# Layer 1's keys and values projected during layer 0's scores, one lag step fewer in layer 0, a split last group, and a projection bias added by a matmul

**Profile.** One profiled execution on the slowest core, in us unless ns is written; L12 is line 12 of the kernel. 1 busy time (PEld: TensorE's weight loads), 2 busy tenths in 40 slices (PEclk: granted clock), 3 DMA queues, 4 the chain that ended last, 5 costly groups with the idle time before them and its releaser, 6 DMA issues.

```text
span 190.5 us, 3244 instructions; the slowest of 8 cores (184.2 to 190.5 us)
## 1 busy us (share of the span) xinstructions
PE 147.2 (77%) x1140; PEld 96.5 (51%) x1140; DVE 135.8 (71%) x300; ACT 75.9 (40%) x146; POOL 55.1 (29%) x82
## 2 busy tenths in 40 slices
PE   5679997479699798498966797979699767776512
PEld 5558775254334454356645476668486433332301
DVE  2256895976967506864979898859838998867483
ACT  2022443057368879202420003131512058789201
POOL 8031428996997697000010000100001000001010
PEclk9999999655858999859999699999979999999995
DMA  4963389910000000000000000003231200000011
GB/s 102 232 177 85 96 202 222 281 32 2 0 9 0 2 3 0 0 3 0 0 0 0 2 0 3 0 14 100 52 83 30 57 1 7 2 5 3 0 55 55
DMA packets 14194, 9.13 MB, mean 48 GB/s; under 512 B 3745, under 2 KB 13729, under 8 KB 14178
## 3 DMA queue, kind: packets, MB, share of 16 engines
q1 hardware_dynamic: 10352, 5.38, 11.6%
q10 hardware_dynamic: 3826, 3.54, 7.5%
HBM read 5.18 MB, written 0.52 MB: 30 GB/s over the span
## 4 chain that ended last, share of the span: by engine, by line
PE 35%; DVE 33%; issue 8%; DMA 8%; ACT 6%; POOL 6%; ACTq 1%; DVEq 0%; SPq 0%
PE banks L265 14%; DVE negmax L1095 9%; PE banks L231 5%; DMA nat_up<-in_L_ffn_w_up 4%; PE banks L250 4%; PE banks L323 3%; DMA w_kv<-in_L_xattn_kv_b 3%; ACT probs L751 3%; PE banks L287 2%; POOL wf L937 2%; PE banks L304 2%; DVE w_amax L1075 2%; POOL w_quantized L950 2%; DVE f L73 2%; DVE grid L74 2%
## 5 line engine op out<-in xcount | busy, mean ns | idle before, releaser
L1095 DVE TENSOR_REDUCE negmax<-banks 128x2 f32<-128x512 f32 x64 | 39.8, 682 | 7.3 <-PE banks L287 7.2
L751 ACT ACTIVATE probs<-banks 128x512 f32<-128x512 f32 x64 | 34.2, 599 | 22.6 <-PE banks L304 22.3
L265 PE MATMUL banks<-w_gu,f_qT 128*128 128x352 f32 x64 | 24.5, 543 | 4.5 <-DVEq L1152 3.0
L456 PE MATMUL banks<-ident 128*128 128x128 f16 x240 | 20.2, 244 | 2.0 <-POOL ident L966 2.0
L265 PEld LDWEIGHTS banks<-w_gu,f_qT 128*128 128x128 f32 x64 | 14.2, 227 | 13.6 <-issue 6.8
L456 PEld LDWEIGHTS banks<-ident 128*128 128x128 f16 x240 | 16.5, 111 | 6.5 <-issue 4.2
L323 PE MATMUL banks<-probs,v_aug 128*32 128x256 f32 x256 | 18.0, 400 | 1.9 <-ACT oT L781 1.0
L287 PE MATMUL banks<-k_stack,q_stack 48*128 48x256 f16 x128 | 14.2, 304 | 5.3 <-DVE negmax L1095 3.8
L304 PE MATMUL banks<-q_stack,k_stack 50*128 50x256 f16 x128 | 13.3, 298 | 6.1 <-DVE negmax L1095 4.6
L265 PE MATMUL banks<-w_dn,w_quantized 128*128 128x256 f32 x48 | 12.9, 426 | 2.8 <-ACT w_quantized L661 2.8
L905 POOL TENSOR_TENSOR rstd_Q<-var_eps_Q,minus_half 128x1 f32<-128x1 f32 (+1 forms) x3 | 1.8, 599 | 43.7 <-DVE var_eps_Q L1021 43.7
(11 more groups left out here) (132 smaller groups left out, 247.0 us busy)
## 6 DMA issues: line engine op xcount, KB each, us to landing
k_stack<-k_parts SPq DMA_DIRECT2D x24, 64.0 KB, 2.5
q_stack<-q_parts SPq DMA_DIRECT2D x13, 64.0 KB, 2.6
nat_gate<-in_L_ffn_w_down ACTq DMA_DIRECT2D x1, 704.0 KB, 11.2
nat_gate<-in_L_ffn_w_gate SPq DMA_DIRECT2D x1, 640.0 KB, 9.4
nat_up<-in_L_ffn_w_up ACTq DMA_DIRECT2D x1, 640.0 KB, 5.7
xr<-in_x SPq DMA_DIRECT2D x2, 256.0 KB, 7.2
out<-y SPq DMA_DIRECT2D x4, 128.0 KB, 1.7
w_kv<-in_L_xattn_kv_w ACTq DMA_DIRECT2D x2, 192.0 KB, 9.4
```

The source lines that it names most:

```text
L265: last = nc.tensor.matmul(dst, a(c), b(c), start=(c == chunks[0]), stop=(c == chunks[-1]))
L456: nc.tensor.matmul(bank(O_BANK)[:, 0:P], ident16[:, :], ident16[:, :], start=True, stop=True)
L751: read(nc.scalar.activation(probs[:, h % 8, :], bank_of(name), ACT.Exp, scale=SCALE), name)
L1095: read(nc.vector.tensor_reduce(negmax[l][b][:, :, j, p], bank_of(name).rearrange("p (t k) -> p t k", t=T), AX_X, ALU.max, negate=True), name)
```

**Starting point.**

| | value |
|---|---|
| time, median of 3 | 192.07 us |
| profiled execution | 192.28 us, span of its slowest core 190.5 us |
| spans of the 8 cores | 184.2 to 190.5 us |
| busy, PE / DVE / ACT / POOL | 147.2 / 135.8 / 75.9 / 55.1 us |
| chain that ended last, by engine | PE 35%, DVE 33%, issue 8%, DMA 8%, ACT 6%, POOL 6% |

**Computes.**

```python
x = x + L0_xattn(layernorm(x), ctx, q_w, q_b, kv_w, kv_b, proj_w, proj_b)   # softmax(q k' / 4) v @ proj_w + proj_b
x = x + L0_ffn(layernorm(x), w_gate, w_up, w_down)    # fp4_linear: input and weight quantized in blocks of 16
x = x + L1_xattn(layernorm(x), ctx, mask, Wq, Wkv)    # no biases, no output projection
x = x + L1_ffn(layernorm(x), ternary_weight, bias, act_scale)  # int8 input, weights -1, 0, 1
# fp4: scale = max(|block|)/6 ; value = nearest of {0, .5, 1, 1.5, 2, 3, 4, 6} * sign * scale
# L1_ffn: clip(round(x/scale), -127, 127) * scale @ (ternary - 1).T + bias
```

**Change tried.**

- The projections `k10`, `k11` and `v11` move from the FFN into steps 4 to 7 of layer 0's attention, beside `v10`, with their copies on ScalarE and VectorE; `keep_busy` at those steps goes. The load of Wkv moves ahead.
- Layer 0's lag falls from 8 to 7. The maxima of layer 1's second batch are grouped 4, 2, 2 instead of 4, 4, and the last half of its outputs uses a shared bank.
- The projection bias enters PSUM by a matmul of a row of ones with the bias; the four GpSimd additions go.
- The second weight's step moves from ScalarE to VectorE, the third weight's to behind `outputs(0, 0)`; GpSimd forms the products of the second weight before it starts the third, and computes batch 0's inverse deviation between the additions and the subtractions of the third.
- The last hidden block is quantized, transposed and multiplied in two parts, with scores of layer 1 between them, and their maxima are taken while VectorE would wait for inverse deviations.
- At the end the last batch's normalization goes token half by token half, batch 0's last linear map is finished earlier, and extra matmuls whose result nobody reads (`keep_busy`, `pass_time`) are added in the FFN and at the end.

```diff
-GROUP = (4, 4)
+
+GROUPS = {(0, 0): (4, 4), (0, 1): (4, 4), (1, 0): (4, 4), (1, 1): (4, 2, 2)}
...
+LAG = (7, 7)
 PIECES = 4
...
     need(step(vec.tensor_scalar(f1, f1, 1.5 * 2.0 ** 22, 1.5 * 2.0 ** 22, ALU.mult, ALU.max)))
+    between()
     need(step(vec.scalar_tensor_tensor(f0, f0, 1.0 - 2.0 ** -22, f1, ALU.mult, ALU.add)))
...
+                dst = bank(O_BANK)
+                if (l, b) == (1, 1) and g >= 2:
+                    if g == 2:
+                        take_bank(pe, "V")
+                    dst = bank_of("V")
+                elif G >= 2 and G % 2 == 0:
...
+                if group_due(l, n):
+                    max_t(l, *group_due(l, n))
...
                 pe.wait_ge(sem(f"o_n_ready0{b}"), T)
                 transpose32(f"OX{b}", o_n[b])
 
+            def project_bias(b):
+
+                pe.wait_ge(sem("loaded_pb"), 32)
+                pe.wait_ge(sem("ones_row_set"), 1)
+                name = f"PJ{b}"
+                take_bank(pe, name)
+                nc.tensor.matmul(bank_of(name), ones_row[:, :], pb[:, :], start=True, stop=False,
+                                 skip_group_check=True)
...
-                tokens(f"PJ{b}", yT[b], w_pj, (P, P), 0)
+                name = f"PJ{b}"
+                for t in range(T):
+                    for c in range(KC):
+                        last = nc.tensor.matmul(bank_of(name)[:, t * C:(t + 1) * C], yT[b][:, c, t * P:(t + 1) * P],
+                                                w_pj[:, c, :], start=False, stop=(c == KC - 1), skip_group_check=True)
+                filled(last, name)
...
+            def last_down(between):
+
+                name = "DN11"
+                for part, chunks in enumerate(PARTS):
+                    pe.wait_ge(sem("hq_ready1"), part + 2)
+                    transpose_part(f"H1{part}1", [hq[:, 1, c * P:(c + 1) * P] for c in chunks])
+                    between(part)
+                    wait_read(pe, f"H1{part}1")
+                    if part == 0:
+                        take_bank(pe, name)
+                    for c in chunks:
+                        last = nc.tensor.matmul(bank_of(name)[:, 0:C], hqT[:, c, P:2 * P], w_dn[:, c, :],
+                                                start=(c == 0), stop=(c == IC - 1))
+                filled(last, name)
...
+            def pass_time(name, times):
+
+                take_bank(pe, name)
+                for n in range(times):
+                    ins = nc.tensor.matmul(bank_of(name)[:, 0:P], ident16[:, :], ident16[:, :], start=True, stop=True)
+                    if n == 0:
+                        filled(ins, name)
+                read(ins, name)
...
-            for n in range(4, 8):
+            attend(0, 4)
+            pe.wait_ge(sem("loaded_kv1"), 16)
+            features("k10", w_kv1, ctxT[0], (CK, CK))
+            attend(0, 5)
+            features("k11", w_kv1, ctxT[1], (CK, CK))
+            attend(0, 6)
+            tokens("v10", ctxT[0], w_kv1, (CK, CK), C)
+            attend(0, 7)
+            tokens("v11", ctxT[1], w_kv1, (CK, CK), C)
+            for n in range(8, 10):
                 attend(0, n)
-                keep_busy(12)
-            attend(0, 8)
-            pe.wait_ge(sem("loaded_kv1"), 16)
-            tokens("v10", ctxT[0], w_kv1, (CK, CK), C)
-            for n in range(9, 13):
+                keep_busy(8)
+            for n in range(10, 13):
                 attend(0, n)
-                if n < 11:
-                    keep_busy(8)
             for n, p, k in ((13, 0, 0), (14, 0, 1), (15, 1, 0), (16, 1, 1)):
                 weight_t(0, p, k)
                 attend(0, n)
             attend(0, 17)
+            o_rows(0, 0)
             attend(0, 18)
-            o_rows(0, 0)
             attend(0, 19)
+            project_bias(0)
+            project_t(0)
             attend(0, 20)
-            project_t(0)
-            attend(0, 21)
             project(0)
-            for n in range(22, 24):
+            for n in range(21, 23):
                 attend(0, n)
             weight_t(1, 0, 0)
             weight_t(1, 0, 1)
-            attend(0, 24)
+            attend(0, 23)
             weight_t(1, 1, 0)
             weight_t(1, 1, 1)
-            attend(0, 25)
+            attend(0, 24)
...
+            keep_busy(10)
             input_t(0, 0)
+            keep_busy(8)
             gates_ups(0, 0)
+            project_bias(1)
...
             input_t(0, 1)
             gates_ups(0, 1)
-            tokens("v11", ctxT[1], w_kv1, (CK, CK), C)
             input_t(1, 1)
+            keep_busy(16)
             hidden_t(1, 0)
+            keep_busy(10)
             down(1, 0)
             gates_ups(1, 1)
-            features("k10", w_kv1, ctxT[0], (CK, CK))
             hidden_t(0, 1)
+            keep_busy(16)
             query1(0)
+            keep_busy(8)
             query1_features(0)
             down(0, 1)
-            features("k11", w_kv1, ctxT[1], (CK, CK))
-            hidden_t(1, 1)
-            down(1, 1)
+            keep_busy(24)
+            last_down(lambda n: attend(1, n))
+            pe.wait_ge(sem("o_bank_read"), 4)
             late_query(0)
-            pe.wait_ge(sem("o_bank_read"), 4)
             keep_busy(8)
+            attend(1, 2)
             late_query_features(0)
-            attend(1, 0)
+            attend(1, 3)
+            late_query(1)
             keep_busy(8)
-            late_query(1)
-            attend(1, 1)
+            attend(1, 4)
...
             o_rows(1, 0)
-            for n in range(11 + LAG[1], 18 + LAG[1]):
+            for n in range(11 + LAG[1], 17 + LAG[1]):
                 attend(1, n)
+            for t in range(T):
+                integers_t(t, 0)
+            attend(1, 17 + LAG[1])
+            for t in range(T):
+                linear(t, 0)
+            pass_time("N3", 4)
             o_rows(1, 1)
-            for b in batches:
-                for t in range(T):
-                    integers_t(t, b)
-                    linear(t, b)
+            pass_time("N4", 32)
+            for t in range(T):
+                integers_t(t, 1)
+            for t in range(T):
+                linear(t, 1)
...
+            load_max(1, 0, 0)
             wait_read(sp, "q111")
             fill_late(1, (1,), 1)
-            for b in batches:
-                for f in range(NP // GROUP[1]):
-                    load_max(1, b, f)
+            load_max(1, 0, 1)
+            for f in range(len(GROUPS[1, 1])):
+                load_max(1, 1, f)
...
+                src = bank_of("V") if (r, half) == (3, 1) else bank(O_BANK)
...
+            load("kv1", w_kv1[0:CK, :, :], wkv1_t.rearrange("(c p) n -> p c n", p=CK))
...
-            load("kv1", w_kv1[0:CK, :, :], wkv1_t.rearrange("(c p) n -> p c n", p=CK))
-            load("pj", w_pj[:, :, :], proj_w.rearrange("(c p) n -> p c n", p=P))
-            load("pb", pb[:, :], proj_b.partition_broadcast(P))
             weight_step(0)
             act.wait_ge(sem("down_padded"), 1)
             load("down", nat["down"][:, :, 0:I], w_down.rearrange("(c p) n -> p c n", p=P))
+            load("pj", w_pj[:, :, :], proj_w.rearrange("(c p) n -> p c n", p=P))
+            for t in range(T):
+                load("pb", pb[:, t * C:(t + 1) * C], proj_b.unsqueeze(0))
             values_in(0, 1)
-            for n in range(5, 9):
-                attend(0, n)
-            weight_step(1)
+            parts_hi("k", 1, 0)
+            attend(0, 5)
+            parts_hi("k", 1, 1)
+            attend(0, 6)
             values_in(1, 0)
-            for n in range(9, 13):
+            attend(0, 7)
+            values_in(1, 1)
+            for n in range(8, 13):
                 attend(0, n)
...
                 for i in range(PIECES):
                     nc.gpsimd.tensor_tensor(piece(wf0, i), piece(wf0, i), piece(f1, i), ALU.add
                                             ).then_inc(sem("w_rounded"), 1)
+                if n == 2:
+                    inverse_deviation("F", 0)
...
-                pool.wait_ge(sem("loaded_pb"), 16)
...
-            weight_products(1)
-            for b in batches:
-                biased(b)
             weight_grid(2)
             weight_products(2)
...
             inverse_deviation("Q", 0)
             for t in range(T):
                 inverse_deviation("Q", 1, t)
-            for b in batches:
-                inverse_deviation("L", b)
+            inverse_deviation("L", 0)
+            for t in range(T):
+                inverse_deviation("L", 1, t)
 
         @block.vector
...
                 dve.wait_ge(sem("w_xn_ready"), (n + 1) * PIECES)
+                if n == 2:
...
+                if (t, b) == (1, 1):
+
+                    for cols, between in ((slice(0, 4 * P), lambda: parts_lo("q", 1, 0)),
+                                          (slice(4 * P, I), lambda: None)):
+                        n = cols.stop - cols.start
```

(155 more changed lines are left out.)

84 lines of the change are left out of this document (42 added, 42 removed).

**Estimate beforehand.** No engine is full throughout; the chain passes between PE and VectorE with waits at stage joints. Savings 3 + 5 + 1.5 + 1 = 10.5 us, of which 8 us kept: 184.0 us, range 179.5 to 189.5 us.

**Effect.** Change in run time: +0.82%.

The changed kernel takes 192.69 us (median of 20 executions, 191.30 to 194.53) against 191.43 us for the kernel before (median of 20): a ratio of 1.0082, 95% interval 1.0052 to 1.0112. It is slower by 0.8%; the forecast was 184.0 us. The profiled execution took 192.81 us, the span of its slowest core is 191.0 us.

A forecast was written before the change was run, and what follows sets the result against it.

The forecast's parts named there:

- Start of the FFN: From the first projection to the first quantized input: one lag step fewer and the deviation inside the weight save 3 us.
- these 5.9: VectorE's waits at the FFN's start: 4.42 us for the first projection, 1.46 us for GpSimd's inverse deviation.
- the strongest way to the other side: Late second and third weights starve GpSimd, delaying gates and down product; VectorE delays maxima: about 194 us; chance of slower 0.06.
- Keys and values in layer 0: Two more key copies and a weight step on VectorE fall into layer 0's idle time; no cost counted.
- the move: Keys computed early remove from the FFN's end a 1.75 us wait, a 0.69 us copy and a second like it: 3.1 us.
- End of the FFN: Early keys save 3.1 us, the filled down-product wait 2.5 us, quantizing in two parts costs 0.5 us: together 5 us saved.
- The last quantization in two parts: At the FFN's end, quantizing in two parts costs about 0.5 us in more instructions.
- the wait of 2.66 us for the last down product: At the FFN's end, filled with two pairs of maxima (1.24 us each) taken out of layer 1, saving 2.5 us.
- End of the kernel: After the FFN: 1.5 us saved for lag and transfer, 1 us for batch 0's results and the split by token halves.
- idle matmuls: Added matmuls, 24 before the last down product, can lie in front of ready work; no separate size given.

**Why the prediction was wrong.**

The main cause of the measured outcome: the third weight is late on GpSimd (its additions start at 65.4 us instead of 60.4 us, medians of the cores), so its subtractions and products (7.7 us) run beside the first input quantization on VectorE. That stretch takes 8.31 us instead of 4.18 us on every core, on the path to the end. TensorE waits 3.0 us for it, and the gates and ups behind that wait run partly at the lower granted clock: 5.7 to 7.3 us, against 5.00 us in the two runs in which the stretch was short and that wait was gone (the weight cut narrow, and the old order of the weights). With that work of GpSimd cut to 16 of 384 columns the kernel took 186.7 us, a ratio of 0.976 to the kernel before, where the changed kernel has 1.008. The rest of the miss, from 0.976 to the forecast 0.96, lies in the smaller terms below.

- **Start of the FFN, forecast 3 us saved; the first quantized input came 3.8 us later (median core).** I added up two waits of VectorE as if removing them left the work beside them as it was. Batch 0's inverse deviation, which GpSimd now computes inside the third weight, did save its part: from the projection sum to `y`, the first rows of the normalized input, it took 2.7 instead of 3.6 us on the slowest cores. The lag step fewer and the bias matmul together shortened the stretch from the last maximum to the projection sum by 0.5 us (10.4 to 9.9 us on core 4); the lag alone was not tried. But the deviation could only be ready early by putting the rest of the weight behind it, and that rest had cost next to nothing, since it ran mostly in VectorE's waits of 4.42 and 1.46 us. The step of the prediction that failed is the sum "I take 3 us of these 5.9 as saved": it has no term for what GpSimd does next and which rows of VectorE that meets, nor for the later orders on VectorE that make the weight late. With the deviation behind the weight again the quantization took 4.17 us, but the kernel the same time (ratio 1.006), because VectorE then waits up to 5.8 us for the weight.
- **Why the weight is late at all.** VectorE's scale of the second weight moved behind eight pairs of maxima (GpSimd waits 6.1 us for it after), its scale of the third behind fifteen, its step of the third behind the outputs (4.35 us of waiting). With the whole schedule of the weights put back the kernel took 188.7 us, ratio 0.986. I had named this as the strongest way to the other side, with a late weight delaying gates and down product and VectorE's extra work delaying the maxima, at 194 us; a late weight it was, and the maxima of layer 0 did end 1.3 us later, but the harm came from running beside VectorE. That 194 us lies near the measured 192.7 us is partly luck.
- **Keys and values in layer 0, priced at nothing there.** The prediction said they fall "into layer 0, where it has idle time". The idle time I had read lay behind the last maximum; the copies were put between maxima, where VectorE had none, and they brought two waits for ScalarE with them: 2.98 us, 3.1 us more from the first to the last maximum. That also made the third weight 3.8 us later. In the FFN the move was forecast to save 3.1 us and saved 0.8 us. With keys and values back in the FFN the kernel was faster (ratio 0.995, median of all executions 0.996), not slower.
- **End of the FFN, forecast 5 us.** From the first quantized input to the last maximum of layer 1 the changed kernel saves 3.2 us (86.8 to 83.6). Two more terms were mis-sized. The last quantization in two parts costs 1.6 us more than in one (8.0 against 6.4 us without the copy inside it), not 0.5. And the wait of 2.66 us for the last down product was not filled with two pairs of maxima but stayed, 1.2 us on three cores and 2.5 to 2.9 us on five. Only one pair stands ahead of it; the scores that feed it were put ahead of the down product on TensorE, which paused 2.1 us before it issued them, and the long waits are those of the cores whose granted clock fell behind the pause.
- **End of the kernel, forecast 2.5 us.** It gave 0.6 us from the last maximum to the last result, and on five of eight cores the last store took about 1.2 us longer (3.1 to 3.5 us from the last result to the end of the span instead of 2.1 to 2.2). Both last results now come 0.7 us apart where they came 1.3 us apart, but that does not explain it: without the idle matmuls they come 0.7 us apart too, and the end takes 2.1 to 2.3 us on every core. The cause stays open.
- **The bias by a matmul, not priced at all.** It takes 1.12 us at the full clock and 2.07 us at the lower one, between the outputs and the projection. Without it VectorE waits 1.05 us less there (on cores at the full clock).
- **The idle matmuls** in front of ready work were named as a risk; without them the kernel is 1.1% slower still.

The Trainium skill, in "SBUF — State Buffer", section "Who interferes with whom", says that VectorE and GpSimd share one pair of ports, held for a whole instruction, when VectorE has two SBUF inputs or runs in a two-port mode, and that a reduction never takes it. The trace agrees: beside GpSimd the operations with two inputs and the scalar ones take 0.81 to 0.94 us instead of 0.29 to 0.43 us, about one GpSimd piece each (0.92 to 1.00 us), while the reduction over `y` takes 0.42 us in both cases.

**What to carry to other kernels.**

When a small result is pulled forward out of a long job on GpSimd, ask where the rest of the job lands: beside VectorE operations on SBUF it can cost more than the wait it ends, here 4.1 us for 0.65 us of wait, and the engine that waits for the longer stretch can lose its clock as well. A helper engine's work is cheapest in the time when the engine it collides with waits for a third one; look for those waits in the trace and count them as used, not as idle. And moving work out of a stage pays only if the stage that takes it has idle time at exactly that place in the engine's order, not somewhere in the stage.

**What the runs showed of the hardware.**

- An elementwise operation of VectorE on 128x256 f32 in SBUF took 0.29 to 0.43 us alone and 0.81 to 0.94 us beside a GpSimd `TENSOR_TENSOR`, the reduction 0.42 us in both cases; GpSimd's own rows lengthen little (products of four pieces 3.69 instead of 3.23 us, subtractions 3.99 instead of 3.89 us).
- A f32 matmul of one row and 512 columns (1.12 us at the full clock) costs per column about as much as one of 128 rows (the projection, four matmuls of 256 columns, 1.99 us): 2.2 and 1.9 ns.
- The granted clock differs between cores of one execution in the same stretch: from 60 to 75 us it was 0.66 on core 6, the slowest of the changed kernel, where the bias matmul took 2.07 us and the projection 3.03 us, and 1.00 on core 2. TensorE had stood idle 2.63 us just before, waiting for the last group of maxima, on core 2 it was 2.24 us; but core 0 stood idle 2.65 us and kept the full clock, so the length of that one pause does not tell which core falls. Core 6:

```profile
60.38 0.28 PE L248 MATMUL banks<-ident,m_parts 128*16 128x128 f16 x2 [2.63 <-DVE m_parts L1200]
...
64.76 2.07 PE L404 MATMUL banks<-pb,ones_row 1*128 1x512 f32 x2
...
70.21 3.03 PE L414 MATMUL banks<-w_pj,yT 128*128 128x256 f32 x8
```

That core had its first projection sum at 73.35 us, 4.4 us behind the median one, and set the time of that execution.

- TensorE's matmuls of the gates and ups took 5.00 us at a granted clock of 1.00 and 5.7 to 7.3 us where it fell behind an idle time of 3.0 us; in the run without the bias matmuls three of eight cores kept 1.00 behind the same idle time.
